# Two-layer graph kernel: first partial sums copied by ScalarE, and the first hundred microseconds reordered

**Profile.** How to read it: one execution, slowest core, us unless ns; L and a number is a source line. 1 busy time by engine, 2 the same in 40 slices (tenths; PEclk the granted TensorE clock), 3 DMA queues, 4 the chain that set the end, 5 groups by cost and what they waited for, 6 DMA issues and landing times.

```text
span 709.6 us, 10088 instructions
## 1 busy us (share of the span) xinstructions
PE 672.7 (95%) x3733; PEld 579.2 (82%) x3733; DVE 585.2 (82%) x977; ACT 437.6 (62%) x492; POOL 276.8 (39%) x382
## 2 busy tenths in 40 slices
PE   1798699999999999999999999989999999999997
PEld 0577588788888888888888999988988988988987
DVE  4999997999999999899997678867677676676674
ACT  4768787867796877968620466646455545445543
POOL 5548463666557446475350565560000000000000
PEclk9999899999999999999999999999999999999999
DMA  8999999999999999999741122343465555565520
GB/s 320 425 421 413 411 416 385 364 406 349 416 417 411 391 420 373 410 426 379 244 147 35 41 75 91 110 157 105 178 218 183 193 183 171 181 208 160 175 82 18
DMA packets 43150, 186.48 MB, mean 263 GB/s; under 512 B 3895, under 2 KB 23512, under 8 KB 27608
## 3 DMA queue, kind: packets, MB, share of 16 engines
q1 hardware_dynamic: 43096, 185.78, 68.4%
HBM read 179.47 MB, written 6.29 MB: 262 GB/s over the span
## 4 chain that ended last, share of the span: by engine, by line
PE 80%; DVE 11%; DMA 4%; issue 2%; ACT 1%; POOL 1%; SPq 0%; DVEq 0%; POOLq 0%; ACTq 0%
PE ps L421 25%; PE ps L422 24%; PE ps L423 24%; PE ps L1789 4%; DVE alo L1075 3%; DMA row<-in_adj_dram 2%; DMA raw<-in_adjT_dram 2%; DVE aggT L1160 1%; DVE mn L1131 1%; DVE aggT L1162 1%; DVE mnb L1136 1%; DVE Wlo L1178 1%; PE ps L1660 1%; PE ps L1698 1%; ACT row L825 1%
## 5 line engine op out<-in xcount | busy, mean ns | idle before, releaser
L421 PE MATMUL ps<-ahi,Ghi 128*128 128x512 f32 x512 | 203.2, 397 | 26.4 <-POOL Glo L688 15.0
L422 PE MATMUL ps<-alo,Ghi 128*128 128x512 f32 x512 | 202.0, 395 | 0.0
L423 PE MATMUL ps<-ahi,Glo 128*128 128x512 f32 x512 | 201.7, 394 | 0.0
L1075 DVE TENSOR_TENSOR alo<-raw,ahi 128x2048 fp32r<-128x2048 f32 (+1 forms) x65 | 162.2, 2524 | 5.5 <-ACT ahi L840 3.5
L421 PEld LDWEIGHTS ps<-ahi,Ghi 128*128 128x128 f32 x512 | 97.9, 191 | 49.3 <-POOL Glo L688 15.1
L825 ACT ACTIVATE row<-row 128x4096 f32<-128x4096 f32 (+1 forms) x32 | 112.3, 3512 | 8.2 <-DMA row<-in_adj_dram 8.2
L423 PEld LDWEIGHTS ps<-ahi,Glo 128*128 128x128 f32 x512 | 97.8, 191 | 20.9
L422 PEld LDWEIGHTS ps<-alo,Ghi 128*128 128x128 f32 x512 | 97.9, 191 | 20.0
L696 POOL CAST ahi<-raw 128x2048 fp32r<-128x2048 f32 x32 | 69.9, 2185 | 54.2 <-PE ps L423 47.8
L840 ACT ACTIVATE ahi<-raw 128x2048 fp32r<-128x2048 f32 (+1 forms) x33 | 61.2, 1858 | 31.8 <-PE ps L423 28.5
L832 ACT ACTIVATE row<-row,nboff 128x4096 f32<-128x4096 f32 (+1 forms) x17 | 61.6, 3623 | 26.1 <-DVE nboff L1138 23.1
(11 more groups left out here) (165 smaller groups left out, 1309.2 us busy)
## 6 DMA issues: line engine op xcount, KB each, us to landing
row<-in_adj_dram SPq DMA_DIRECT2D x30, 2048.0 KB, 11.7
raw<-in_adjT_dram SPq DMA_DIRECT2D x56, 1024.0 KB, 8.9
adjr<-in_adj_dram SPq DMA_DIRECT2D x16, 1024.0 KB, 5.6
offr<-in_adj_dram SPq DMA_DIRECT2D x15, 1024.0 KB, 5.1
raw<-in_adjT_dram SPq DMA_DIRECT2D x16, 512.0 KB, 7.2
xg<-in_x_dram SPq DMA_DIRECT2D x16, 256.0 KB, 7.6
row<-in_adj_dram SPq DMA_DIRECT2D x4, 1024.0 KB, 11.6
xa<-in_x_dram SPq DMA_DIRECT2D x4, 512.0 KB, 4.0
```

Of the source, the lines that this page charges most:

```text
L421: e.matmul(o, lh, rh, start=first, stop=False)
L422: e.matmul(o, lh, rl, start=False, stop=False)
L423: return e.matmul(o, ll, rh, start=False, stop=last)
L1075: dve.tensor_tensor(alo[w % RAWS][:, part], raw[w % RAWS][:, part], ahi[w % RING_A][:, part].bitcast(F32), ALU.subtract).then_inc(lo_dve, 1)
```

**Old kernel.**

| engine | busy us | share of the span |
|---|---|---|
| TensorE | 672.7 | 95% |
| VectorE | 585.2 | 82% |
| ScalarE | 437.6 | 62% |
| GpSimd | 276.8 | 39% |

**Computes.**

```python
h = relu(layernorm(x))                    # x 4096 x 256
deg = adj.sum(axis=1)                     # adj 4096 x 4096
dis = (deg + 1e-8) ** -0.5
x = x + ((dis[:, None] * adj * dis[None, :]) @ h) @ W.T + b
h = relu(layernorm(x))
q, k, v = h @ Wq.T + bq, h @ Wk.T + bk, h @ Wv.T + bv
a = where(mask, q @ k.T / 16, 0)          # mask: both nodes in the same graph
s = softmax((a + adj + adj) * where(mask, 1, -1e6)) * mask
x = x + s @ v
```

**Modification.** The copies of the banks after sweep 1 (all eight) and after sweep 3 (four of eight) move from VectorE to ScalarE, with a semaphore of their own. The graph rows and the masks (`penn`) are made before the first row sum. Block 1 is split in halves. Of the loads, raw 4 stands ahead of row 3, rows 4 to 7 stand one by one between raws 7 to 11, and the x tiles and biases later. On VectorE the minima and the second `moments` stand behind low parts that they preceded. On ScalarE the exponential of row 0 stands behind the row sum of tile 3 and that of row 2 behind the row sum of tile 4. The sum, the number of transfers and their sizes are as before.

```diff
+FIRST_READ = 12
+ACC_ALL = 8 * SUPERS - FIRST_READ
+ACC_END = ACC_ALL + 2 * NQ
...
-            load_raw(0); load_row(1); load_raw(1); load_raw(2); load_row(2); load_raw(3); load_row(3); load_x(1)
-            load_raw(4)
-            load_raw(5); load_raw(6); load_row(4); load_raw(7); load_row(5); load_raw(8); load_raw(9)
-            load_row(6)
-            load_biases(); load_raw(10); load_raw(11); load_row(7); load_x(2); load_raw(12); load_raw(13)
+            load_raw(0); load_row(1); load_raw(1); load_raw(2); load_row(2); load_raw(3); load_raw(4); load_row(3)
+            load_raw(5); load_raw(6); load_x(1); load_raw(7); load_row(4); load_raw(8); load_row(5); load_raw(9)
+            load_row(6); load_raw(10); load_row(7); load_raw(11)
+            load_biases(); load_raw(12); load_x(2); load_raw(13)
...  (GpSimd)
-            split(1); scaled(1)
+            split(1, FIRST); scaled(1); split(1, SECOND)
             split(3); degree(2); scaled(2); degree(3); scaled(3)
-            split(5); feature_scales(1)
-            split(7); degree(4); scaled(4); degree(5)
+            split(5)
+            split(7); feature_scales(1); degree(4); scaled(4); degree(5)
...  (ScalarE)
+            def gather_first(v, j0, j1):
+
+                sc, qi = SWEEP[v][1:3]
+                for j in range(j0, j1):
+                    if j == 7:
+                        act.wait_ge(sweep_done, v + 1)
+                    else:
+                        act.wait_ge(unit_done, unit_count(v, j))
+                    lo = CW * sc + QW * (j // 2)
+                    act.activation(aggT[:, j % 2, lo:lo + QW], ps[j][:, :], ACT.Copy).then_inc(first_read, 1)
...
-            rowsum(0); graph_rows()
-            split(0, FIRST); split(0, SECOND); scaled(0); rowsum(1); scaled(1)
-            split(2); exp_row(0); rowsum(2); scaled(2); rowsum(3)
-            split(4); scaled(3)
-            split(6); exp_row(2); rowsum(4); rowsum(5); scaled(4)
-            split(8); scaled(5); rowsum(6)
+            graph_rows(); rowsum(0)
+            split(0, FIRST); scaled(0); split(0, SECOND); rowsum(1); scaled(1)
+            split(2); gather_first(1, 0, 8); rowsum(2); scaled(2)
+            split(4); gather_first(3, 0, 4); rowsum(3); scaled(3); exp_row(0)
+            split(6); rowsum(4); scaled(4); exp_row(2)
+            split(8); rowsum(5); scaled(5); rowsum(6)
             split(10); scaled(6); exp_row(4); rowsum(7)
...  (VectorE)
-            moments(0); upper_sum(0); graphs(); fast_flag()
-            split(0, FIRST, 1); upper_sum(1); split(0, SECOND, 2); least_first(0); least_second(0)
-            split(1)
-            split(2); gather(1, 0, 8)
-            split(3); least_first(2); gather(3, 0, 3)
-            split(4); gather(3, 3, 8); least_second(2); moments(1)
-            split(5)
+            moments(0); graphs(); fast_flag(); upper_sum(0); least_first(0)
+            split(0, FIRST, 1); split(0, SECOND, 2); upper_sum(1); least_second(0)
+            split(1, FIRST, 1); split(1, SECOND, 2)
+            split(2)
+            split(3); least_first(2)
+            split(4); gather(3, 4, 8)
+            split(5); least_second(2)
             split(6); gather(5, 0, 8)
-            split(7); least_first(4); gather(7, 0, 3); least_second(4); gather(7, 3, 8)
-            split(8)
-            split(9); least_first(6)
-            split(10)
+            split(7); moments(1)
+            split(8); gather(7, 0, 8); least_first(4)
+            split(9); least_second(4)
+            split(10); least_first(6)
             split(11); least_second(6)
...  (TensorE)
-                if qi:
-                    pe.wait_ge(acc_done, 8 * (qi - 1) + j + 1)
+                if qi == 1 or qi == 2 and 8 + j < FIRST_READ:
+                    pe.wait_ge(first_read, 8 * (qi - 1) + j + 1)
+                elif qi:
+                    pe.wait_ge(acc_done, 8 * (qi - 1) + j + 1 - FIRST_READ)
...
-                    if v == 0:
-                        pe.wait_ge(lo_dve, h + 1)
+                    if v < 2:
+                        pe.wait_ge(lo_dve, 2 * v + h + 1)
```

More of the change, by code:

```diff
@@ L66 @@
 SUPERS = 2 * (len(GS) - 1)
-ACC_END = 8 * SUPERS + 2 * NQ
+FIRST_READ = 12
+ACC_ALL = 8 * SUPERS - FIRST_READ
+ACC_END = ACC_ALL + 2 * NQ
 LAST_USE = {SWEEP[v][0]: v for v in range(TAIL)}
@@ L75, in hi_rank @@
 def hi_rank(w):
-    return sum(hi_on_pool(i) == hi_on_pool(w) for i in range(w + 1)) + (not hi_on_pool(w))
+    return sum(hi_on_pool(i) == hi_on_pool(w) for i in range(w + 1)) + 1
 def raw_count(w):
@@ L278, in gnn_kernel @@
         unit_done = sem("unit_done")
+        first_read = sem("first_read")
         acc_done = sem("acc_done")
@@ L396, in wait_lo @@
         def wait_lo(e, w):
-            e.wait_ge(lo_dve, w + 2)
+            e.wait_ge(lo_dve, w + 3)
         def ring_plan(fast):
@@ L689, in scaled, with split @@
                                    ALU.subtract).then_inc(g_lo, 1)
-            def split(w):
+            def split(w, part=slice(0, CW)):
                 pool.wait_ge(raw_loaded[w % RAWS], raw_count(w))
@@ L695, in split @@
                     pool.wait_ge(sweep_done, w - RING_A + 1)
-                pool.tensor_copy(ahi[w % RING_A][:, :], raw[w % RAWS][:, :]).then_inc(hi_pool, 1)
+                pool.tensor_copy(ahi[w % RING_A][:, part], raw[w % RAWS][:, part]).then_inc(hi_pool, 1)
             def shares(cols, greatest, g_n, link, l_n, done, exps, e_n, zdone):
@@ L763, in chunks @@
                         split_agg(c + 3)
+            FIRST, SECOND = slice(0, HALF // 2), slice(HALF // 2, HALF)
             feature_scales(0); degree(0); scaled(0); degree(1)
-            split(1); scaled(1)
+            split(1, FIRST); scaled(1); split(1, SECOND)
             split(3); degree(2); scaled(2); degree(3); scaled(3)
-            split(5); feature_scales(1)
-            split(7); degree(4); scaled(4); degree(5)
+            split(5)
+            split(7); feature_scales(1); degree(4); scaled(4); degree(5)
             split(9); scaled(5); degree(6)
@@ L854, in split_agg @@
             def split_agg(c):
-                act.wait_ge(acc_done, 8 * SUPERS + 2 * c + 2)
+                act.wait_ge(acc_done, ACC_ALL + 2 * c + 2)
                 if c:
@@ L1071, in split @@
                 if hi_on_pool(w):
-                    dve.wait_ge(hi_pool, hi_rank(w))
+                    dve.wait_ge(hi_pool, n or hi_rank(w))
                 else:
@@ L1151, in gather @@
                 r, sc, qi, first, last = SWEEP[v]
+                if qi in (2, 3):
+                    dve.wait_ge(first_read, 8 if qi == 2 else FIRST_READ)
                 for j in range(j0, j1):
@@ L1612, in sweep_tail @@
                         if h == 0:
-                            pe.wait_ge(acc_done, 8 * SUPERS - 4 + 2 * c + k + 1)
+                            pe.wait_ge(acc_done, ACC_ALL - 4 + 2 * c + k + 1)
                         for b in range(2 * h, 2 * h + 2):
```

**After the run.** The kernel now needs 1.7% more time.

The changed kernel takes 721.61 us (median, 721.35 to 726.5) against 710.71 us for the kernel before: a ratio of 1.0171, 95% interval 1.0126 to 1.0216, or 10.9 us slower. These are medians of four executions each. The direction was forecast; the time lies above the range that was given.

A forecast was written before the change was run, and what follows sets the result against it. In the first 100 us no engine alone was taken to set the pace, with VectorE and DMA full; later TensorE keeps any loss. 3 to 4 us won, about 8.5 lost: 4.5 slower, 715.5 us, range 708 to 720.

The forecast's parts named there:

- The faster start: Sweep 0: degree(0)'s product takes 0.2 instead of 3.50 us without the masks, starting it 3.3 us earlier; about 4 until sweep 4.
- The lead lost at sweep 5: ScalarE: row sum of tile 3 near 42 instead of 37.5 us, then a serial chain; sweep 5 near 53.5 instead of 55.4.
- Sweep 8: Later moments(1) delays tile 4, the exponential of row 2 and block 8; sweep 8 near 78 us instead of 79.2.
- what the empty load queue costs: Load queue: row 4 waits for the exponential of row 0, about 5 us of empty queues, and again at row 6.
- the late row sum of tile 7: ScalarE: this late sum puts sweep 11 near 102 us; it began near 97.7 before.
- given back or lost, about 8.5 us: Whole sum: the losses set against 3 to 4 us won early, leaving the kernel 4.5 us slower.
- sweep 9: VectorE: gathering and a minimum ahead of block 9 cost this sweep some 2 us.
- The other side: Load halts stay hidden, block 8 ready when sweep 7 ends: 5.5 us gap vanishes, 704 us; faster by over 0.3%: 0.2.

**Why the direction was right and the size wrong.**

**The cause.** The first layer runs in sweeps of TensorE. Each sweep needs a block of 1 MiB, split by other engines into a high and a low part, and the scaled features of a tile, for which a row of 2 MiB has to be summed. The kernel got 10.9 us slower because three pieces of work were put later: the exponentials of rows 0 and 2 on ScalarE, which free the buffers of rows 4 and 6, and the statistics of tiles 4 to 7 on VectorE, on which the second exponential came to depend. All loads are issued in order by one queue, so a row that waits for its buffer stops the blocks behind it. Row 4 was issued at 52.4 instead of 31.5 us and row 6 at 76.4 instead of 55.4, and between 40 and 80 us the loads fell from 418 to 251 GB/s. These three moves alone, in the kernel before, cost 9.8 us (720.81 against 711.01). With the statistics and the first exponential moved back and all else as changed, the kernel took 711.50 against 711.13, a ratio of 1.0006 (0.9986 to 1.0026). Both are needed: with the statistics alone moved back it took 717.87, with the first exponential alone 723.16. Making the copies on VectorE again gave 719.87, so they are worth 2 to 4 us, and the old order of the loads gave nothing back (724.86). That doesn't make the rest of the change free: with both moves undone sweep 0 began 3.6 us earlier than in the kernel before, and the lead was lost again, at sweep 5 (57.20 against 55.45) and at sweeps 10 and 11, which waited for a product that GpSimd makes only behind a late block.

**The faster start: right.** It was said that sweep 0 would start 3.3 us earlier, as a small product of GpSimd would no longer run beside the masks, and that the lead would be 4 us until sweep 4. The product took 0.19 us, beside a minimum of VectorE:

```profile
15.14 0.19 POOL L681 TENSOR_TENSOR gs<-hs,dis 128x1 f32<-128x1 f32 x1
```

Before, it had taken 3.50. Sweep 0 began at 18.20 instead of 21.66, sweep 1 was 4.2 us ahead, and sweep 4 ended 3.3 us ahead (at 48.8 against 52.0). The Trainium skill (SBUF — State Buffer, Who interferes with whom) says that VectorE and GpSimd share a pair of SBUF ports, and that where they contend one is blocked for the whole length of the other's instruction. The trace agrees with this in part: the product of before, from 15.05 to 18.55, was held not over one VectorE instruction but over the rest of the masks, until 17.29, and the low part behind them, until 18.49.

**The lead lost at sweep 5: right in kind, too small.** Sweep 5 was put at 53.5 us (the terms named for it, from 42, add up to 53.0) and came at 55.45, exactly as before, so nothing of the lead was left instead of 1.9. The serial chain from the late row sum of tile 3, which began at 42.44, was followed correctly, but the low part of block 5 was taken at 2.2 us and measured 3.95: GpSimd was making the high part of block 7 at the same time, the second of the two casts in the first line. The timelines of both engines after:

```profile
49.43 3.73 POOL L698 CAST ahi<-raw 128x2048 fp32r<-128x2048 f32 x2
```

```profile
51.36 3.95 DVE L1089 TENSOR_TENSOR alo<-raw,ahi 128x2048 fp32r<-128x2048 f32 x1 [6.01 <-POOL ahi L698]
```

By the same section of the Trainium skill, a VectorE instruction with two SBUF inputs contends with a GpSimd one that reads SBUF, and this pair is of that kind. The trace agrees: the next low part, beside idle GpSimd, took 2.28 us.

**Sweep 8: right in kind, 3 us short.** It was put near 78 and came at 81.25: 2 us are the step above, carried along, and 0.7 is the first bank of PSUM, gathered only after block 8's low part; the rest stays open. The chain itself is in the trace: statistics at 66.85, tile 4 scaled at 71.64, exponential of row 2 at 72.60, block 8 at 76.29, its low part at 78.22. VectorE had been idle for 6.0 us ahead of 51.36; with the statistics moved into that idle time, sweep 8 started at 76.24.

**The step that failed: what the empty load queue costs.** The halts were named ("about 5 us of empty queues, and again"), but they have no term of their own in the sum. Sweep 11 was put near 102 by ScalarE's chain alone, the late row sum of tile 7, as if the blocks were there. They weren't. In the trace after, GpSimd stood waiting for block 11 until 95.28 and for block 13 until 103.71, and the low words (`Glo`) of tiles 6 and 7 were next in its program:

```profile
95.28 1.89 POOL L698 CAST ahi<-raw 128x2048 fp32r<-128x2048 f32 x1 [3.66 <-DMA raw<-in_adjT_dram]
97.14 0.74 POOL L690 TENSOR_TENSOR Glo<-gf,Ghi 128x256 fp32r<-128x256 f32 x1
...
103.71 2.71 POOL L698 CAST ahi<-raw 128x2048 fp32r<-128x2048 f32 x1 [1.97 <-DMA raw<-in_adjT_dram]
106.38 0.73 POOL L690 TENSOR_TENSOR Glo<-gf,Ghi 128x256 fp32r<-128x256 f32 x1
```

So sweep 10 waited 1.65 us and sweep 11 3.50, and sweep 11 began at 107.17, not near 102. Both waits are nearly all due to the blocks: the high words of tile 6 had been there since 92.7, and those of tile 7 were begun at 102.64. For tile 4 the low words were ready 1.2 us after that point, so without block 13 sweep 11 could have begun near 103.9 (an estimate from these rows). With the three late moves alone, in the kernel before, sweep 8 was 2.2 us early and sweep 11 6.9 late: there the loss began at the waits behind blocks 11 and 13 (3.69 and 4.05 us).

The term "given back or lost, about 8.5 us" measured 4.2 + 9.5 = 13.7 us by sweep 11. Of the 5.2 us by which sweep 11 missed its forecast, 3.3 were already there at sweep 8, more than half of them from the low part at 3.95, and 1.9 came behind it. So two terms were too small, that low part and the halts: the waits for blocks were 5.15, but part of them was hidden in the number by what the forecast had put at the row sum of tile 7 and at sweep 9 (2 us, measured 1.17). Another 2 us followed by sweep 17: seven matmuls at 0.43 us apiece instead of 0.23 behind the gap, and 0.6 more waiting at sweep 17.

The late loads could have been counted ahead of the run: two waits of known place, worth 7 and 9 us in a stretch where the DMA engines had moved 418 GB/s without pause, could not be made up before the blocks were wanted. By the Trainium skill (DMA: Bandwidth & Descriptors, Where 436 GB/s comes from), the ports of SBUF end at 435 GB/s; in the changed kernel the stretch from 140 to 150 us, among the fullest, moved 433, so little was left to catch up with. The same section expects the HBM side to bind near 358, which the 418 over 40 us exceed; the measurement decides.

**The other side.** It was said that if the halts stayed hidden and the gap before sweep 8 vanished, the time would be 704 us; the two gains named for it, 5.5 us and 3 to 4, would give 702. With the statistics and the first exponential moved back that gap did vanish, but one late issue, of row 6 at 66.8, remained, and the time was 711.5. A kernel in which no load waits and the rest is as changed was not tried.

**What to carry to other kernels.**

In a kernel whose loads are issued by one in-order queue, work that frees a load buffer can be on the path even when nobody waits for its result. Before moving it later, find the load it releases and all loads behind that one, and count the missing bytes against when each is wanted. If the trace shows the DMA engines full in that stretch, the missing bytes may not be made up before they are wanted. Here 16 us' worth of them went with a loss of 10.9 us, while 7 us' worth, with both moves undone, cost no more than the early lead. The wait can show several sweeps later, at an engine that stands in order behind a block that hasn't landed.

**What the runs showed of the hardware beyond that.**

- Contention of VectorE and GpSimd hits tiny operations too. A 128 x 1 product of GpSimd took 0.19 us beside an idle VectorE or a minimum, and 2.32 us where it began together with a low part of VectorE (2.28 us), in the kernel with both moves undone; a low part took 3.95 instead of 2.28 us beside a high part on GpSimd.
- The same wait doesn't always lower TensorE's clock. In the second layer TensorE waited 2.19 us at one place in the kernel before, and was granted 0.66 of the full clock, a mean of its levels of 1.2 and 2.4 GHz, in the 5 us behind it, and 0.96 between 460 and 500 us. The changed kernel waited 2.23 us at the same place of its program, with as much TensorE work in that stretch, and was granted 1.00. The first line is of before, the second of after:

```profile
460.00:500.00 40.00, 37.81 (x241) 34.11 (x240) 27.34 (x81) 19.55 (x39) 14.57 (x16) 0.96 0.36 124
```

```profile
460.00:500.00 40.00, 37.77 (x273) 34.89 (x272) 29.96 (x100) 23.63 (x53) 20.71 (x24) 1.00 0.38 133
```

  By these rows the lower clock cost the kernel before about 1.6 us (an estimate: 0.04 of 40 us), which fits the span's being 10.1 us longer where the sweeps had been 11.6 us behind. What decides it was not tested.
